# The hyperbolic layer of a graph network: 32 steps for the edges' coefficients, fewer passes over the nodes, and VectorE's programs of two edge passes written out

### Which function is being tuned?

```python
def mobius_add(x, y, c):
    x2, y2 = _sqnorm(x), _sqnorm(y)
    xy = jnp.sum(x * y, axis=-1, keepdims=True)
    num = (1.0 + 2.0 * c * xy + c * y2) * x + (1.0 - c * x2) * y
    den = 1.0 + 2.0 * c * xy + c * c * x2 * y2
    return num / jnp.maximum(den, MIN_NORM)
def logmap(p, base, c):
    sub = mobius_add(-base, p, c)
    sn = _norm(sub)
    return 2.0 / (sqrt(c) * _lam(base, c)) * _artanh(sqrt(c) * sn) * sub / sn
# the layer, c = 1
msg = logmap(x[src], x[dst], c) * edge_weight[:, None]
agg = segment_sum(msg, dst)
u = expmap(agg, x, c)                      # tanh of the norm, then mobius_add(x, second)
h = mobius_matvec(weight, u, c)            # u @ W.T, norms, artanh, tanh
h = mobius_add(h, expmap0(bias, c), c)
h_tan = relu(logmap0(h, c))
out = x_in + project(expmap0(h_tan, c), c)
```

### Which lines change?

VectorE's programs of the attention pass and of the hyperbolic edges' pass are written out for all 52 groups. The coefficients of a group take 32 steps instead of 41 and two requests to ScalarE of two functions each instead of three of one; the coefficient of the sender goes straight into the column that TensorE reads. In the nodes' part the norms of the nodes come from the edges' pass, the squared norms after a scaling are worked out from those before it, no tile is scaled by itself, dots are no longer linked one by one, the bias is handled as a 26th column, and ScalarE takes the first half of both combinations, the evictions of the product and the ReLU.

```diff
                 pipeline(dve, (2, greatest(1, late)), (2, raise_tables), (0, select), (3, add_up(range(H))),
-                         (1, greatest(0, early)), (2, scores), (3, add_up(range(H, G))), (2, scale))
+                         (1, greatest(0, early)), (2, scores), (3, add_up(range(H, G))), (2, scale),
+                         written_out=True)
 
             @block.scalar
             def _(act):
@@ -1925,95 +1926,57 @@
                     ch.link(dve.scalar_tensor_tensor(S.x[:], S.acc[:, :, 0:D], 0.0, S.x[:], ALU.max, ALU.add))
...
-def coefficients(c, dve, b, X, Y, V, w, ask):
+def coefficients(c, dve, b, al, X, Y, V, w, ask):
     tt, ts, stt = dve.tensor_tensor, dve.tensor_scalar, dve.scalar_tensor_tensor
-    den, rd, A, B, s2, s2m, r1, s, p, m, r2, cw, large = (b(k) for k in range(13))
-    c.step(stt(A, V, -2.0, Y, ALU.mult, ALU.add))
+    den, rd, A, B, s2, s2m, r1, p, m, r2, cw, plus, minus = (b(k) for k in range(13))
+    s = den
+    c.step(stt(A, V, 2.0, Y, ALU.mult, ALU.subtract))
     c.step(ts(B, X, -1.0, 1.0, ALU.mult, ALU.add))
     c.link(tt(den, X, Y, ALU.mult))
-    c.step(tt(s2, A, X, ALU.add))
+    c.step(tt(s2, X, A, ALU.subtract))
     c.link(stt(den, V, -2.0, den, ALU.mult, ALU.add))
-    c.step(ts(rd, den, 1.0, MIN_NORM, ALU.add, ALU.max))
-    c.step(ts(s2, s2, 0.0, None, ALU.max))
-    c.link(ts(den, den, 1.0, 0.0, ALU.add, ALU.max))
-    c.step(ts(cw, B, MIN_NORM, None, ALU.max))
+    c.step(stt(cw, B, MIN_NORM, w, ALU.max, ALU.mult))
+    c.link(ts(rd, den, 1.0, MIN_NORM, ALU.add, ALU.max))
     c.link(dve.reciprocal(rd, rd))
-    c.step(ts(A, A, 1.0, None, ALU.add))
-    c.link(tt(den, den, rd, ALU.mult))
-    c.step(tt(cw, cw, w, ALU.mult))
-    c.link(tt(s2, s2, den, ALU.mult))
-    c.link(tt(s2, s2, rd, ALU.mult))
+    c.step(stt(den, den, 1.0, rd, ALU.add, ALU.mult))
+    c.link(stt(s2, s2, 0.0, rd, ALU.max, ALU.mult))
+    c.step(tt(cw, cw, rd, ALU.mult))
+    c.link(stt(s2, den, 0.0, s2, ALU.max, ALU.mult))
     c.link(ts(s, s2, 1e-18, None, ALU.max))
-    def series():
+    def half_of_series():
         c.link(ts(s2m, s2, 0.05, None, ALU.min))
         c.link(ts(r1, s2m, 1.0 / 11, None, ALU.mult))
-        c.link(stt(r1, r1, 1.0 / 9, s2m, ALU.add, ALU.mult))
-    def more_series():
-        c.step(tt(cw, cw, rd, ALU.mult))
-        c.link(stt(r1, r1, 1.0 / 7, s2m, ALU.add, ALU.mult))
-        c.step(ts(large, s2, 0.04, None, ALU.is_gt))
-        c.link(stt(r1, r1, 1.0 / 5, s2m, ALU.add, ALU.mult))
-    def last_of_series():
-        c.step(dve.reciprocal(m, s))
-        c.link(stt(r1, r1, 1.0 / 3, s2m, ALU.add, ALU.mult))
-        c.link(ts(r1, r1, 1.0, None, ALU.add))
-    ask(ACT.Ln, p, s, 1.0, series)
-    ask(ACT.Exp, p, p, 0.5, more_series)
+        for k in (9, 7):
+            c.link(stt(r1, r1, 1.0 / k, s2m, ALU.add, ALU.mult))
+    ask(((ACT.Ln, p, s, 0.0, 1.0), (ACT.Exp, p, p, 0.0, 0.5)), half_of_series)
     c.link(dve.reciprocal(m, p))
-    c.link(stt(m, s, 0.5, m, ALU.mult, ALU.mult))
-    c.link(stt(s, p, 0.5, m, ALU.mult, ALU.add))
-    c.link(ts(p, s, 1.0 - 2.0 ** -23, None, ALU.min))
-    c.link(ts(m, p, -1.0, 1.0, ALU.mult, ALU.add))
-    c.link(dve.reciprocal(m, m))
-    c.link(stt(p, p, 1.0, m, ALU.add, ALU.mult))
-    ask(ACT.Ln, p, p, 1.0, last_of_series)
-    c.link(stt(r2, p, 0.5, m, ALU.mult, ALU.mult))
-    c.link(tt(r2, r2, r1, ALU.subtract))
-    c.link(tt(r2, r2, large, ALU.mult))
+    c.link(tt(m, s, m, ALU.mult))
+    c.link(tt(m, m, p, ALU.add))
+    c.link(ts(p, m, 0.5, 1.0 - 2.0 ** -23, ALU.mult, ALU.min))
+    def series():
+        c.step(dve.reciprocal(m, m))
+        for k in (5, 3):
+            c.link(stt(r1, r1, 1.0 / k, s2m, ALU.add, ALU.mult))
+    ask(((ACT.Ln, plus, p, 1.0, 1.0), (ACT.Ln, minus, p, 1.0, -1.0)), series)
+    c.link(tt(r2, plus, minus, ALU.subtract))
+    c.link(tt(r2, r2, m, ALU.mult))
+    c.link(stt(r2, r2, -1.0, r1, ALU.add, ALU.subtract))
+    c.link(stt(r2, s2, 0.04, r2, ALU.is_gt, ALU.mult))
     c.link(tt(r1, r1, r2, ALU.add))
-    c.link(tt(cw, cw, r1, ALU.mult))
-    c.step(stt(A, A, -1.0, cw, ALU.mult, ALU.mult))
+    c.link(stt(cw, r1, 1.0, cw, ALU.add, ALU.mult))
+    c.step(stt(al, A, 1.0, cw, ALU.subtract, ALU.mult))
     c.link(tt(B, B, cw, ALU.mult))
-    return A, B
...
-                        def ask(func, out, in_, scale, gap):
+                        def ask(work, gap):
                             if isinstance(q.n, int) and q.n < 2:
-                                jobs.append((func, out, in_, scale))
+                                jobs.append(work)
                             asked[0] += 1
                             dve.sem_inc(act_ask, 1)
                             gap()
-                            dve.wait_ge(act_done, q.n * 3 + asked[0])
+                            dve.wait_ge(act_done, q.n * 4 + 2 * asked[0])
                         dve.wait_ge(dotted, 2 * (q.n + 1) * (G + 1))
                         if more:
                             columns(q.next())
-                        al, be = coefficients(c, dve, lambda k: cols[:, h, k, :], X[:, h], Y[:, h], V[:, h], wts[:, h],
-                                              ask)
-                        c.link(dve.tensor_copy(rows[:, q.slot, :, D], al))
+                        coefficients(c, dve, lambda k: cols[:, h, k, :], rows[:, q.slot, :, D], X[:, h], Y[:, h],
+                                     V[:, h], wts[:, h], ask)
                         dve.sem_inc(ready, 1)
                         for work in gaps:
                             work()
@@ -2135,7 +2097,7 @@
                                 dot(q, t)
                     pipeline(dve, (0, lambda q: one_hots(dve, S, q, onehot_b, local, selected)),
-                             (0, first_dots), (1, coefs))
+                             (0, first_dots), (1, coefs), written_out=True)
                     accumulate(dve, S, Group(GROUPS - 1, (GROUPS - 1) % U, GROUPS // U, GROUPS - 1), ids, D + 1, 4,
                                summed, added)
@@ -2143,9 +2105,12 @@
                 def _(act):
                     def answer(q):
                         h = q.slot % 2
-                        for n, (func, out, in_, scale) in enumerate(jobs[3 * h:3 * h + 3]):
-                            act.wait_ge(act_ask, q.n * 3 + n + 1)
-                            act.activation(out, in_, func, scale=scale).then_inc(act_done, 1)
+                        for n, work in enumerate(jobs[2 * h:2 * h + 2]):
+                            act.wait_ge(act_ask, q.n * 2 + n + 1)
+                            for i, (func, out, in_, offset, factor) in enumerate(work):
+                                if i and in_ is work[0][1]:
+                                    act.wait_ge(act_done, q.n * 4 + 2 * n + 1)
+                                act.activation(out, in_, func, bias=offset, scale=factor).then_inc(act_done, 1)
```

More of the change, by code:

```diff
@@ L2015, in hyperbolic @@
     FILL_EVERY = 2
-    COEF = 41
+    COEF = 32
     with phase(nc, "hyp") as (sb, sem):
@@ L2039, in _ @@
                                                          ALU.mult, ALU.add, nodes[:, t, D:D + 1]))
-                    ch.sync()
+                    ch.link(dve.tensor_copy(S.x2[:], nodes[:, :, D]))
                     dve.sem_inc(filled, 1)
@@ L2194, in hyperbolic, with col, one @@
         w, bias = sb("w", [128, K, D]), sb("bias", [P, D])
-        v, cols = sb("v", [P, NB, D]), sb("cols", [P, 18, NB])
+        v, cols = sb("v", [P, NB, D]), sb("cols", [P, 22, NB + 1])
         uT = sb("uT", [128, 2, K, P])
[L2197 to L2200, removed]
+        junk = sb("junk", [P, 4, D])
+        loaded, u_ready, turned, turned_out, product, emptied, factors, scaled, joined, rectified = (
+            sem(x) for x in ("loaded", "u_ready", "turned", "turned_out", "product", "emptied", "factors", "scaled",
+                             "joined", "rectified"))
         jobs = []
+        acc = S.acc[:, :, 0:D]
+        nodes_only, both = slice(0, NB), slice(0, NB + 1)
+        (x2, V, Y, X, n2, n2b, un, unb, c1, c2, rd, p, pb, m, mb_, at, g, s2m, r1, plus, minus, by) = range(22)
+        def col(k, part=nodes_only):
+            return cols[:, k, part]
+        def one(k, t):
+            return cols[:, k, t:t + 1]
         with nc.Block() as block:
@@ L2212, in _, with ask @@
                 tt, ts, stt = dve.tensor_tensor, dve.tensor_scalar, dve.scalar_tensor_tensor
[L2213 to L2218, removed]
+                made = [0]
+                def ask(*work, gap=None):
+                    jobs.append(work)
                     dve.sem_inc(act_ask, 1)
+                    if gap:
+                        gap()
@@ L2220, in ask @@
                     dve.wait_ge(act_done, len(jobs))
[L2222 to L2234, removed]
@@ L2247, in combine @@
-                def combine(out, a, b):
-                    for t in range(NB):
-                        ch.step(ts(out[:, t, :], a[:, t, :], c1[:, t:t + 1], None, ALU.mult))
```

(78 more changed lines are left out.)

95 lines of the change are left out of this document (3 added, 92 removed).

### What does the profiler show before the change?

The page is one execution under the profiler, slowest core; times in us unless marked ns, Lnnn a source line. Parts: engine busy times, 40 slices in busy tenths (PEclk is TensorE's granted clock), DMA queues, the critical chain, the costliest instruction groups (busy, mean ns, idle before and its releaser), DMA issues. The chain is left out here.

```text
span 8260.6 us, 92108 instructions
## 1 busy us (share of the span) xinstructions
PE 5414.6 (66%) x22602; PEld 3835.7 (46%) x22603; DVE 4265.3 (52%) x12420; ACT 2307.5 (28%) x4457; POOL 3552.3 (43%) x3280
## 2 busy tenths in 40 slices
PE   2875777777379577789946666249965645653671
PEld 1553555655346444454534444126644434432561
DVE  9002788888722677554557777851134434443003
ACT  1222444444112233221124444113322212220220
POOL 4767777777422277300024444000017727742430
PEclk9998777777579898888967666659987777775796
DMA  2443433333221566400012222000013323321341
GB/s 56 117 110 91 125 106 108 106 105 104 54 71 42 92 185 185 112 1 9 11 48 64 64 60 57 2 8 12 12 43 101 103 56 100 103 62 57 114 125 68
DMA packets 412789, 629.37 MB, mean 76 GB/s; under 512 B 160612, under 2 KB 281543, under 8 KB 412426
## 3 DMA queue, kind: packets, MB, share of 16 engines
q0 software_dynamic: 176192, 350.67, 16.7%
q1 hardware_dynamic: 236234, 275.07, 11.1%
HBM read 483.04 MB, written 141.49 MB: 76 GB/s over the span
## 5 line engine op out<-in xcount | busy, mean ns | idle before, releaser
L748 POOL DMA_INDIRECT conv_rows<-rows_b,end_dst x832 | 818.7, 984 | 1388.3 <-SPq L2488 1135.3
L780 DVE TENSOR_TENSOR acc<-acc,ps 125x257 f32 (+1 forms) x1664 | 701.5, 422 | 763.7 <-PE ps L2534 575.5
L2534 PE MATMUL ps<-conv_rows,conv_weight_of 128*125 128x256 f32 x1664 | 629.4, 559 | 528.4 <-DMA conv_rows<-rows_b,end_dst 374.2
L748 POOL DMA_INDIRECT hyp_rows<-rows,end_dst x416 | 410.8, 987 | 960.8 <-SPq L2049 493.0
L2534 PEld LDWEIGHTS ps<-conv_rows,conv_weight_of 128*125 128x125 f32 x1664 | 474.5, 293 | 683.2 <-issue 416.4
L311 POOL DMA_INDIRECT records_src<-by_src_edge_stage,by_src_edge_slot x400 | 565.8, 1415 | 499.0 <-DMA by_src_edge_stage<-edge_rows 381.4
L748 POOL DMA_INDIRECT gat_rows<-rows,end_dst x416 | 504.5, 1213 | 255.1 <-PE ps L1057 132.3
L475 POOL DMA_INDIRECT records_dst<-front_back,front_dst_addr x400 | 499.7, 1249 | 263.5 <-issue 263.5
L1373 PE MATMUL ps<-xT,experts_w 128*128 128x500 f32 (+1 forms) x1344 | 547.4, 544 | 56.8 <-DMA experts_w<-in_L_ffn_w 32.2
L748 POOL DMA_INDIRECT mpnn_rows<-rows_b,end_src x416 | 457.5, 1100 | 278.3 <-POOLq L1565 151.8
L1527 ACT ACTIVATE experts_hid<-ps,experts_consts 128x500 f32<-128x500 f32 (+1 forms) x448 | 302.3, 678 | 937.1 <-PE ps L1373 830.2
(11 more groups left out here) (572 smaller groups left out, 10747.1 us busy)
## 6 DMA issues: line engine op xcount, KB each, us to landing
mpnn_edge<-records_src SPq DMA_DIRECT2D x104, 512.0 KB, 4.0
edge_rows<-front_edge_ring SPq DMA_DIRECT2D x100, 503.9 KB
by_src_edge_stage<-edge_rows SPq DMA_DIRECT2D x100, 503.9 KB
xT<-in_L_ffn_w SPq DMA_DIRECT2D x68, 512.0 KB
conv_rows<-rows_b,end_dst POOLq DMA_INDIRECT x832
front_attr<-in_edge_attr SPq DMA_DIRECT2D x100, 125.0 KB
rows_b<-acc SPq DMA_DIRECT2D x3, 3125.0 KB
second_w<-in_L_ffn_w SPq DMA_DIRECT2D x1, 8192.0 KB
```

Of the source, the lines that this page charges most:

```text
L748: pool.indirect_dma_start(out=rows[:, n % U, t, :], out_offset=None, in_=table, in_offset=bass.IndirectOffsetOnAxis(ap=ends[:, n * G + t:n ...
L780: dve.tensor_tensor(here, here, S.ps[0:P, t % banks, 0:width], ALU.add).then_inc(added, 1)
L2534: pe.matmul(S.ps[0:P, t, 0:D], weight_of[:, q.slot, t, :], rows[:, q.slot, t, :], start=True, stop=True).then_inc(summed, 1)
```

### How fast was the old version?

| what | value |
|---|---|
| median of 3 | 8269.71 us |
| profiled execution, its span | 8262.33 us, 8260.6 us |
| busy in the span: PE, DVE, POOL, ACT | 66%, 52%, 43%, 28% |
| attention pass, 1100 to 2050 us: DVE busy, PE busy, PEclk | 763.03 of 950 us, 718.36 us, 0.77 |
| hyperbolic edges' pass, 4310 to 5150 us: DVE busy, PE busy, PEclk | 636.48 of 840 us, 549.91 us, 0.74 to 0.69 |
| hyperbolic nodes' part, 5200 to 5445 us: DVE busy, PE busy, ACT busy | 209.02, 30.24, 27.01 of 245 us |
| one linked 128x8 step of the chain: busy, start to start | 0.17, 0.20 us |
| the same without a wait for it: start to start | 0.08 us |

### What was expected?

VectorE was taken to set the pace wherever the change acts. From 8270 us, 105 for the nodes' part, 105 for the hyperbolic edges' pass and 45 for the attention pass were subtracted: 8015 us, between 7940 and 8110.

### What happened to the run time?

New time over old: 0.9634, so faster.

The changed kernel takes 7968.14 us (median of four executions, 7962.07 to 7974.4), the kernel before 8271.77 us in its four: a ratio of 0.9634 with a 95% interval of 0.9617 to 0.965, 304 us less. 8015 us was predicted.

The account below looks back on a forecast made before the run.

Parts of the forecast that it names:

- the three places: Nodes' part 105 us less, hyperbolic edges' pass 105 us less, attention pass 45 us less.
- Attention pass, 45 us predicted: Half-maximum line waits 18.7 us for issue in 950; with followers and vanished register work, about 1 us over 44 groups.
- The price of the loop in the hyperbolic edges' pass: Groups take 17.7 us looped, 15.4 written out; only 1.2 us of it counted for 44 groups: 53 us.
- Nine steps and one request fewer: Hyperbolic edges' pass: steps of 0.08 to 0.2 us, 1.3 us a group, 52 groups: 68 us, 50 after TensorE waits.
- the two terms: Hyperbolic edges' pass: 53 us for writing out the loop and 50 us for nine steps fewer, together 105 us.
- Nodes' part, 105 us predicted: From 245 to about 140 us, by fewer dot and scaling passes, unlinked dots and work moved to ScalarE.
- Unlinking a dot: Nodes' part: dots no longer linked one by one give some 6 us.
- its own pace: Nodes' part: ScalarE's pace takes some of the gain back, about 0.4 us a tile.
- What was moved to it: Nodes' part: ReLU and half of each combination to ScalarE, 20 us; 25 evictions, 10.6 us plus 17.9 us waiting, overlap dots.
- passes that are gone: Nodes' part: ten passes of 25 dots become six, 47 us; two scaling passes of 6.7 us go.
- The strongest way to the other side: Both edge passes: 88 written-out groups stall 3.12 us each, 275 us, ending at 8290 us; chance of slower 0.03.

### Why was the prediction right, and which of its terms were not?

The kernel went from 8271.77 to 7968.14 us, a ratio of 0.9634 (0.9617 to 0.965); 8015 us was predicted, with 7940 to 8110. The direction, the three places and the range held. Of 305.9 us that the three parts lost in the traces, 255 were foreseen: about right in the attention pass, too little in the two others.

The main cause is that VectorE set the pace in all three parts and has less to do or to wait for in each: less idle time in the loops of both edge passes, a shorter chain of small steps for each group of edges, and half the time in the nodes' part. Pieces of it were put back alone in the finished kernel: the attention pass in its loop cost 44.7 us of its pass, the edges' pass in its loop 53.4 us, the 41 steps 31.5 us, ScalarE's share on VectorE 40.8 us and the linked dots 14.2 us.

- **Attention pass, 45 us predicted: the size was right, the account of it incomplete.** It went from 1323.2 to 1279.3 us, 43.9 less, with VectorE's busy time nearly the same (1046.58 and 1044.57 us). Written out in the old kernel with nothing else changed, the pass took 1282.8 us and the kernel a ratio of 0.9933 (0.9916 to 0.995). The prediction went by VectorE's wait for issue at one line, 18.7 us in 950 us, and put the rest at about 1 us a group by judgement. That wait fell by 12.2 us; a wait for ScalarE at the same line, 12.7 us, went altogether, and the prediction did not name it.
- **The price of the loop in the hyperbolic edges' pass, 53 us predicted: half of what it was worth in the old kernel.** The trace before showed 17.7 us a group in the loop and 15.4 us in the groups already written out, and the prediction took only 1.2 of these 2.3 us, on the grounds that the other engines stay in loops and that TensorE's granted clock was lower later on. That the others stay in loops did not hold it back: with the old 41 steps the pass took 926.9 us in the loop and 824.2 us with VectorE's program written out, 102.7 us, 2.3 us for each of 44 groups, as the trace before had it. The lower clock did not stay: it was 0.70 over the looped pass and 0.76 over the straight one, and the same 2080 matmuls kept TensorE busy for 601.9 and 560.6 us. So the 102.7 us hold a change of clock too. VectorE's own waits for TensorE's sums speak against the clock as the cause, 86.0 us in 840 us in the loop and 92.1 us in 741 us written out, but no run separated the two. With 32 steps the clock was 0.74 and 0.75, and there the loop was worth 53.4 us.
- **Nine steps and one request fewer, 50 us predicted after 18 us set aside for waits: too high on top of the written-out program.** Put back there, the 41 steps cost 31.5 us, 0.6 us a group and not 1.0. They are 43.7 us of VectorE's busy time, where 68 were counted; and the waits that the shorter chain runs into are not those for TensorE's sums that the prediction named, but 13.1 us for the rows that TensorE looks up and 14.5 us for ScalarE's answers; those for the sums fell by 12.3 us. In the loop the same steps and request were worth 80.8 us (926.9 against 846.1), 1.6 us a group.
- **How the two terms combine: not foreseen.** Written out alone the pass loses 102.7 us, with the shorter chain alone 80.8 us, with both 134.2 us, 49.3 less than the two together. The prediction cut each term by a guess, 48 us off the loop and 18 off the steps, and came out at 103 us for the two; 2.3 us for 44 groups and 1.3 us for 52 in full are 169. Of the 49.3 us the traces show some: in the finished kernel VectorE waits for ScalarE's answers 14.5 us, in the loop with 32 steps 3.5 us, so there part of what the loop costs falls into a wait that is there without it. And the time that a looped group loses inside a round is 1.7 us with 41 steps and 0.7 us with 32, while the beginning of a round costs 2.7 and 2.4 us. What makes up the rest, the clock or the steps themselves, stays open. That in the finished kernel the loop would cost 53.4 us, the number predicted, is luck.
- **Nodes' part, 105 us predicted: 127.8 us measured (248.7 to 120.9).** Three sizes were off. Unlinking a dot was priced at 0.04 us and gives up to 0.12: with the 150 dots linked again the part took 14.2 us more, where 6 were foreseen. ScalarE was expected to take 10 us of the moved work back by its own pace: it runs the first combination in 10.07 us beside VectorE's 9.99, and VectorE waits for it 3.3 us in the whole part. What was moved to it was priced too high in turn, so that the net of the move nearly came true: with ScalarE's share put back on VectorE the part took 161.7 us, 40.8 more, where 38.5 follow from the prediction. The remaining 72.8 us, if the pieces add up, stand against 60 foreseen for passes that are gone: four passes of dots at 0.47 us are 47 us, two scaling passes 13.3. The last 12 us, with the bias's own chain and the shorter chains of small steps in them, were not isolated.
- **The strongest way to the other side**, that straight code would stall once a group as a round of the loop does: it did not happen. No one-hot matrix waits for issue in the written-out pass, and the instruction queue carries 201 packets instead of 284. Either loop put back adds its share: 36 packets in the attention pass and 44 in the edges' pass, four in each of 11 rounds there, beside the 3.06 us of idle time at the start of one. The Trainium skill, in "Runtime: NRT & Kernel Launch", section "Instruction fetch mechanics", says that instructions are prefetched in sequence and that a taken branch to a page outside a small window makes the engine wait while that page is fetched. The trace agrees: the loop pays at each round, in time and in packets, and the straight program, though longer, does not. The loop's other cost, a dot that starts 0.17 us after its copy inside a round against 0.07 us in the straight program, is read from the traces alone.

### What carries over to other kernels?

Where an engine that sets the pace runs hundreds of instructions of 0.1 to 0.5 us, compare a stretch of its trace that is written out with one that is looped, at the same lines, and take the whole difference: here it was 2.3 us in 17.7 for each group, and writing out gave it back. Do not add to such a term the full price of a shorter chain; the second of the two is worth less (31.5 us after 102.7, or 53.4 after 80.8), so price it in the kernel that the first one leaves. A shorter chain also arrives sooner at what it waits for: here 27.6 us of new waits, with 12.3 us fewer for TensorE's sums, stood against 43.7 us of work saved. And do not charge for a second engine's pace without a row for it: ScalarE beside VectorE cost 3.3 us of waits where 10 were set aside.

### What did the runs show of the hardware?

- **A chain of waits between independent instructions costs VectorE 0.12 us each here.** 125x256 dots that each write an accumulator came every 0.47 us when each waited for the one before and every 0.35 us with up to four in flight. The Trainium skill, "VectorE: DVE Perf Modes", section "The DRAIN you can't avoid", tells of eight copies that took the same time with a semaphore after each as with one after the last. For these dots this case differs: 150 of them took 14.2 us longer linked, and the measurement decides.
- **The same two instructions stand further apart in a loop, but not everywhere in it.** In the looped edges' pass with 32 steps a dot follows its copy by 0.17 us inside the chain of coefficients (4624.49 and 4624.66 us), and by 0.06 us in the run of dots after the chain (4614.65 and 4614.71 us), as in the straight program. What differs is when VectorE's sequencer does the register work for the wait between them. For the first pair, and then for the second:

```profile
L2047 DVEq FUSED_REGOPS  x1: 57/57/57, 4624.5 to 4624.5; - x1
```

```profile
L2045 DVEq FUSED_REGOPS  x1: 53/53/53, 4614.4 to 4614.4; - x1
```

  Inside the chain it stands between the copy and the dot; in the run of dots it runs 0.2 us ahead of the copy. In the straight program no such instruction stands at these lines.
- **The last experts' layer, which no kernel touches, takes 906 to 928 us, and its granted clock varies too.** A stretch of 200 us in the middle of it, in the kernel before, the changed one and the one with attention in its loop:

```profile
7800.00:8000.00 200.00, 144.42 (x858) 128.83 (x856) 20.24 (x67) 49.90 (x165) 78.27 (x132) 0.91 0.43 128
```

```profile
7490.00:7690.00 200.00, 149.93 (x780) 134.23 (x779) 18.77 (x60) 45.52 (x151) 71.69 (x120) 0.79 0.38 118
```

```profile
7530.00:7730.00 200.00, 149.92 (x836) 132.52 (x834) 20.59 (x66) 48.66 (x162) 77.46 (x130) 0.85 0.40 129
```

From the convolution's last gather to the end of the span these kernels took 911.5, 928.2 and 906.3 us. The two longest of the eight profiled executions, 928.2 and 925.4 us, have the two lowest clocks there, 0.79 and 0.77; the others, 906 to 916 us, stand at 0.84 to 0.91. This one layer moves a whole execution by as much as the smaller parts of the change are worth, which is why these were judged by their own stretches and not by the median. What decides the clock there was not tried.

- **A lower recorded clock need not mean slower matmuls.** In the first 817 us, ahead of all that was changed, the profiled execution of the changed kernel has a granted clock of 0.55 and the one before 0.96, and TensorE is busy 508.17 and 508.00 us for the same 1373 matmuls. So a clock is read together with the busy time of equal work, as above for the edges' pass.
